# Window attention and low-rank FFN on eight cores: head 1's P transposed by DMA, weights loaded in pieces, scores in halves of 320 columns

**Trace summary.** How to read it: one execution, slowest core, us unless ns; L and a number is a source line. 1 busy time by engine, 2 the same in 40 slices (tenths; PEclk the granted TensorE clock), 3 DMA queues, 4 the chain that set the end, 5 groups by cost and what they waited for, 6 DMA issues and landing times.

```text
span 936.9 us, 18538 instructions; the slowest of 8 cores (934.1 to 936.9 us)
## 1 busy us (share of the span) xinstructions
PE 881.0 (94%) x6440; PEld 500.6 (53%) x6440; DVE 545.5 (58%) x1621; ACT 426.7 (46%) x927; POOL 36.5 (4%) x73
## 2 busy tenths in 40 slices
PE   3669999999999999999999999999899999997995
PEld 1434665656646556566665665656444455453442
DVE  1115766666676666666666666666764536536544
ACT  1225666665666656666556666566510322230000
POOL 3100000000000000000000000001000000000000
PEclk9988999999999999999999999999899999999998
DMA  8998638665093273445518317114979285003212
GB/s 137 162 155 150 79 66 139 91 98 96 7 137 62 36 96 55 88 52 91 97 16 127 73 24 142 29 69 79 206 155 227 43 147 90 1 1 134 89 48 90
DMA packets 22026, 86.36 MB, mean 92 GB/s; under 512 B 2672, under 2 KB 2672, under 8 KB 18864
## 3 DMA queue, kind: packets, MB, share of 16 engines
q0 software_dynamic: 9504, 53.51, 32.3%
q1 hardware_dynamic: 12432, 31.68, 17.6%
HBM read 125.91 MB, written 8.59 MB: 144 GB/s over the span
## 4 chain that ended last, share of the span: by engine, by line
PE 88%; DMA 6%; DVE 2%; issue 1%; ACT 1%; POOL 0%; DVEq 0%; SPq 0%; ACTq 0%; POOLq 0%
PE psP L385 17%; PE psP L356 16%; PE psP L369 12%; PE psT L457 9%; PE psS L617 6%; PE psP L504 6%; PE psS L504 6%; PE psS L405 5%; PE psP L617 5%; PE psP L484 4%; DMA sb<-gscr 3%; DMA sb<-xt 2%; DMA gscr<-sb 1%; PE psT L564 1%; PE psP L581 0%
## 5 line engine op out<-in xcount | busy, mean ns | idle before, releaser
L428 DVE CUSTOM_DVE_ANT_0 sb<-psS,sb 128x641 f32<-128x641 f32 (+4 forms) x256 | 171.5, 689 | 85.8 <-PE psS L405 65.8
L439 ACT ACTIVATE sb<-sb 128x641 bf16<-128x641 f32 x256 | 211.8, 832 | 19.9 <-DVE sb L428 15.8
L356 PE MATMUL psP<-sb 128*128 128x512 bf16 x768 | 185.3, 384 | 20.7 <-DMA sb<-xt 20.7
L385 PE MATMUL psP<-sb 128*128 128x256 bf16 x1536 | 186.8, 276 | 4.6 <-DMA sb<-wv 4.6
L473 ACT ACTIVATE sb<-psT 128x640 bf16<-128x640 bf16 x128 | 90.1, 704 | 219.7 <-PE psT L457 219.7
L385 PEld LDWEIGHTS psP<-sb 128*128 128x128 bf16 x1536 | 147.3, 99 | 25.2 <-issue 5.8
L369 PE MATMUL psP<-sb 128*128 128x512 bf16 x512 | 123.8, 384 | 0.0
L356 PEld LDWEIGHTS psP<-sb 128*128 128x128 bf16 x768 | 71.4, 99 | 94.2 <-issue 27.4
L457 PE MATMUL psT<-sb 128*128 128x128 bf16 x1280 | 115.2, 221 | 5.8 <-ACT sb L473 3.8
L421 DVE CUSTOM_DVE_ANT_0 sb<-psS,sb 128x512 f32<-128x512 f32 (+3 forms) x128 | 62.6, 489 | 99.5 <-PE psS L405 92.6
L457 PEld LDWEIGHTS psT<-sb 128*128 128x128 bf16 x1280 | 82.8, 98 | 60.4 <-issue 40.3
(11 more groups left out here) (100 smaller groups left out, 596.3 us busy)
## 6 DMA issues: line engine op xcount, KB each, us to landing
sb<-gscr SPq DMA_DIRECT2D x32, 320.0 KB, 5.9
sb<-wk POOLq DMA_DIRECT2D x16, 512.0 KB, 9.7
sb<-wv POOLq DMA_DIRECT2D x8, 1024.0 KB, 17.1
sb<-wq POOLq DMA_DIRECT2D x16, 512.0 KB, 11.2
sb<-gscr SPq DMA_DIRECT2D x32, 256.0 KB, 7.5
sb<-wo POOLq DMA_DIRECT2D x4, 2048.0 KB, 24.1
sb<-wt POOLq DMA_DIRECT2D x4, 2048.0 KB, 15.9
y<-sb SPq DMA_DIRECT2D x16, 512.0 KB, 3.2
```

The costliest lines, as they stand in the source:

```text
L356: tok = put("T", lambda t, i=i: t.matmul(bank_ap(bank, [1, 512]), b(WK[pr % 2] + i * 128, [1, 128]), b(XT[blk] + i * 512, [1, 512]), start ...
L385: tok = put("T", lambda t, i=i: t.matmul(bank_ap(bank, [1, 256]), b(XT[blk] + i * 512 + part * 128, [1, 128]), b(WV[g % 2] + i * 256, [1, ...
L428: ttr_last[pr] = ttr_tok[u, hh] = put("V", lambda v: v.tensor_tensor_reduce(out=f(sx + 2 * halo, [1, 641 - halo]), in0=p(psS[hh], halo, [1 ...
L439: e_tok[u, hh] = put("S", lambda s: s.activation(b(PB[u % 3 * 2 + hh], [1, 641]), f(SX[u % 2 * 2 + hh], [1, 641]), ACT.Exp, bias=f(st + 4 ...
```

**Timings so far.**

| | before |
|---|---|
| median of 3 runs | 939.73 us |
| the profiled execution: time, span | 938.47 us, 936.9 us |
| TensorE busy over the span | 881.0 us (94%) |
| VectorE, ScalarE busy | 545.5 us (58%), 426.7 us (46%) |
| 0 to 55 us: TensorE busy, clock, DMA share | 29.70 us, 0.94, 0.97 |
| 55 to 110 us | 46.52 us, 0.91, 0.80 |
| 200 to 300 us | 100.00 us, 1.00, 0.42 |
| 200 to 300 us: VectorE, ScalarE busy | 65.67 us, 61.70 us |
| 500 to 600 us | 100.00 us, 1.00, 0.40 |
| 660 to 720 us | 55.12 us, 0.94, 0.90 |
| 800 to 920 us | 112.76 us, 0.97, 0.16 |

**Reference program.**

```python
# x [1, 8192, 2048]; 32 heads of 64; window 512; blocks of 512 queries see the block before and their own
q, k, v = x @ Wq, x @ Wk, x @ Wv
scores = einsum('bnqhd,bnkhd->bhnqk', qb, kc) * 64 ** -0.5 + bias   # bias: difference of two Gaussians of distance
scores = where((dist >= 0) & (dist < 512), scores, -1e30)
m = maximum(scores.max(-1), sink)
p = exp(scores - m)
attn = (p @ vc) / (p.sum(-1) + exp(sink - m)) @ Wo
x = layernorm(x + attn)
base = x @ weight.T
w = top-2 of softmax(x @ router_w.T) over 8 experts, renormalised
low = sum over experts of w_e * (x @ lora_A[e].T) @ lora_B[e].T * 2      # rank 16, 128 columns for all experts
x = layernorm(x + base + low)
```

**Patch.** Head 1's P in pairs 1 to 14 goes by a DMA transpose from SBUF to SBUF, issued by SyncE after the normalisation, in place of five TensorE transposes and a VectorE copy. Head 1 has six P buffers and head 0 three (six in turn before), the f32 scores two in place of four. Of these pairs, P times V stands five steps after a block's last step, not three. The scores are two parts of 320 columns in place of 512 and 128. Weights (wk, wq, wv, wo) come in pieces of 512 columns with a token each, the GpSimd ring has 16 semaphores in place of 8, the iota stands ahead of most first loads, and pair 1's bias waits for the last piece of x. In the Wo part four groups in place of two are begun ahead; the FFN part has the transposes, routers and low-rank operands of tiles 4 to 7 earlier; the last tile's second norm is shared between VectorE and ScalarE.

```diff
 ENGINE_SEM = {"T": "sT", "V": "sV", "S": "sS", "G": "sG"}
-DMA_RING = {"Y": [f"dY{i}" for i in range(12)], "G": [f"dG{i}" for i in range(8)]}
+DMA_RING = {"Y": [f"dY{i}" for i in range(12)], "G": [f"dG{i}" for i in range(16)]}
 ALL_SEMS = list(ENGINE_SEM.values()) + DMA_RING["Y"] + DMA_RING["G"]
...
     VS = [take(3072) for _ in range(2)]
-    PB = [take(642) for _ in range(6)]
+    PB = [[take(642) for _ in range(3)], [take(642) for _ in range(6)]]
     PT = [[take(2560) for _ in range(2)] for _ in range(2)]
...
     HB = [[take(2 * 512) for _ in range(2)] for _ in range(2)]
-    SX = [take(2 * 642) for _ in range(4)]
+    SX = [take(2 * 642) for _ in range(2)]
     LATE2 = top[0]
...
     LNS = [take(2 * 32) for _ in range(8)]
-    DGP = SX[3]
+    DGP = SX[1]
     SETUP = PT[0][0]
...
     def load_wk(pr):
-        wk_tok[pr] = load_cast(WK[pr % 2], wk_in, pr * 128, NI * 128, 2048,
-                               after=[wk_done.get(pr - 2)])
+        wk_tok[pr] = [load_cast(WK[pr % 2] + 512 * j, wk_in, pr * 128, NI * 128, 512,
+                                after=[wk_done.get(pr - 2)], c0=512 * j) for j in range(4)]
 
     def load_wq(pr):
-        wq_tok[pr] = load_cast(WQ[pr % 2], wq_in, pr * 128, NI * 128, 2048,
-                               after=[wq_done.get(pr - 2)])
+        wq_tok[pr] = [load_cast(WQ[pr % 2] + 512 * j, wq_in, pr * 128, NI * 128, 512,
+                                after=[wq_done.get(pr - 2)], c0=512 * j) for j in range(4)]
 
     def load_wv(g):
-        wv_tok[g] = load_cast(WV[g % 2], wv_in, g * 128, NI * 256, 4096,
-                              after=[wv_done.get(g - 2)])
+        wv_tok[g] = [load_cast(WV[g % 2] + 512 * j, wv_in, g * 128, NI * 256, 512,
+                               after=[wv_done.get(g - 2)], c0=512 * j) for j in range(8)]
 
...
     load_wk(0)
-    load_wk(1)
-    load_x(0)
-    load_wv(0)
-    load_wq(0)
-    load_x(1)
     regs = {}
...
                                       allow_small_or_imprecise_dtypes=True), mark=True)
+    load_wk(1)
+    load_x(0)
+    load_wv(0)
+    load_wq(0)
+    load_x(1)
     load_x(2)
...
         after=[t_gh], dma=True) for k in range(2)]
-    t_pz = [vop(lambda v, k=k: v.memset(p(psS[k], 640, [1, 1]), 0.0)) for k in range(2)]
+    t_pz = [vop(lambda v, k=k: v.memset(p(psS[k], 192 + 640, [1, 1]), 0.0)) for k in range(2)]
 
...
 
-    def load_bias(pr):
+    def load_bias(pr, gate=None):
         for hh in range(2):
...
                 in_=bass.AP(g_dram, h * GW, [[1, 128], [1, 640]])),
-                after=[t_g[0], ttr_last.get(pr - 2)], dma=True)
+                after=[t_g[0], ttr_last.get(pr - 2), gate], dma=True)
             halo_tok[pr, hh] = put("Y", lambda y, h=h, pr=pr, hh=hh: y.dma_start(
...
                 in_=bass.AP(g_dram, (32 + h) * GW, [[1, 128], [1, 512]])),
-                after=[t_g[1], ttr_halo_last.get(pr - 2)], dma=True)
+                after=[t_g[1], ttr_halo_last.get(pr - 2), gate], dma=True)
 
...
                 b(XT[blk] + i * 512, [1, 512]), start=(i == 0), stop=(i == NI - 1)),
-                after=[wk_tok[pr], x_tok[blk][i // 4], bank_free[k]], mark=(i == NI - 1))
+                after=[wk_tok[pr][i // 4], x_tok[blk][i // 4], bank_free[k]], mark=(i == NI - 1))
             yield 512
...
                 b(XT[blk + 1] + i * 512, [1, 512]), start=(i == 0), stop=(i == NI - 1)),
-                after=[wq_tok[pr], x_tok[blk + 1][i // 4], bank_free[k]],
+                after=[wq_tok[pr][i // 4], x_tok[blk + 1][i // 4], bank_free[k]],
                 mark=(i == NI - 1))
...
                 b(WV[g % 2] + i * 256, [1, 256]), start=(i == 0), stop=(i == NI - 1)),
-                after=[wv_tok[g], x_tok[blk][i // 4], bank_free[k]], mark=(i == NI - 1))
+                after=[wv_tok[g][i // 2], x_tok[blk][i // 4], bank_free[k]], mark=(i == NI - 1))
             yield 256
...
             for hh in range(2):
-                c0, w = ((0, 512), (512, 128))[part]
+                c0, w = 320 * part, 320
                 s_tok[u, hh] = put("T", lambda t, hh=hh, c0=c0, w=w: t.matmul(
-                    p(psS[hh], c0, [1, w]),
+                    p(psS[hh], 192 + c0, [1, w]),
                     b(QT[pr % 2] + tile * 128, [1, 128], row=64 * hh, rows=64),
...
         st = STA[u % 4]
-        sx = SX[u % 2 * 2 + hh]
+        sx = SX[hh]
         halo = (4 - c) * 128 if n == 0 else 0
...
             first = put("V", lambda v: v.tensor_tensor_reduce(
-                out=f(sx, [1, halo]), in0=p(psS[hh], 0, [1, halo]),
+                out=f(sx, [1, halo]), in0=p(psS[hh], 192, [1, halo]),
                 in1=f(HB[pr % 2][hh], [1, halo]), scale=1.0, scalar=HUGE,
                 op0=ALU.add, op1=ALU.min, accum_out=f(st + 4 * hh, [1, 1])),
-                after=[s_tok[u, hh], halo_tok[pr, hh], e_tok.get((u - 2, hh))], mark=True)
+                after=[s_tok[u, hh], halo_tok[pr, hh], e_tok.get((u - 1, hh))], mark=True)
             ttr_halo_last[pr] = first
...
         ttr_last[pr] = ttr_tok[u, hh] = put("V", lambda v: v.tensor_tensor_reduce(
-            out=f(sx + 2 * halo, [1, 641 - halo]), in0=p(psS[hh], halo, [1, 641 - halo]),
+            out=f(sx + 2 * halo, [1, 641 - halo]), in0=p(psS[hh], 192 + halo, [1, 641 - halo]),
             in1=f(BI[pr % 2][hh] + 2 * halo, [1, 641 - halo]), scale=1.0, scalar=init,
...
             after=[s_tok[u, hh], bias_tok[pr, hh], sink_tok[pr, hh], first,
-                   e_tok.get((u - 2, hh))], mark=True)
+                   e_tok.get((u - 1, hh))], mark=True)
 
     ttr_tok = {}
+
+    def pslot(u, hh):
+        return PB[hh][u % (3, 6)[hh]]
+
+    def by_dma(u, hh):
+        return hh == 1 and 0 < steps[u][0] < 15
 
...
         e_tok[u, hh] = put("S", lambda s: s.activation(
-            b(PB[u % 3 * 2 + hh], [1, 641]), f(SX[u % 2 * 2 + hh], [1, 641]), ACT.Exp,
+            b(pslot(u, hh), [1, 641]), f(SX[hh], [1, 641]), ACT.Exp,
             bias=f(st + 4 * hh + 2, [1, 1]), scale=-1.0,
             accum_out=f(st + 8 + 2 * hh, [1, 1])),
-            after=[ttr_tok[u, hh], tr_tok.get((u - 3, hh))], mark=True)
+            after=[ttr_tok[u, hh], tr_tok.get((u - (3, 6)[hh], hh))], mark=True)
 
...
         for hh in range(2):
-            pb = PB[u % 3 * 2 + hh]
+            pb = pslot(u, hh)
             norm_tok[u, hh] = put("V", lambda v, hh=hh, pb=pb: v.tensor_scalar_mul(
...
                 after=[rec, e_tok[u, hh]], mark=True)
+            if by_dma(u, hh):
+                pr, n, c = steps[u]
+                pt_tok[u, hh] = tr_tok[u, hh] = put("Y", lambda y, hh=hh, pb=pb, n=n, c=c:
+                    y.dma_start_transpose(out=b(PT[n][hh] + c * 640, [128, 5], [1, 128]),
+                                          in_=b(pb, [1, 640])),
+                    after=[norm_tok[u, hh], pv_last.get((pr - 1, n))], dma=True)
 
...
             tr_tok[u, hh] = put("T", lambda t, k=k: t.transpose(
-                p(psT, k * 128, [1, 128]), b(PB[u % 3 * 2 + hh] + k * 128, [1, 128]),
+                p(psT, k * 128, [1, 128]), b(pslot(u, hh) + k * 128, [1, 128]),
                 b(IDB, [1, 128])), after=[norm_tok[u, hh], psT_free[0], t_id],
...
             b(WO[oc] + i * 512, [1, 512]), start=first, stop=last),
-            after=[wo_tok[oc], at_tok[i, t // 4], bank_free[k]], mark=last)
+            after=[wo_tok[oc][i], at_tok[i, t // 4], bank_free[k]], mark=last)
 
...
         rs = ln_scales(t, 1)
+        shift = None
+        if t == 7:
+            shift = put("V", lambda v: v.scalar_tensor_tensor(
+                out=f(ls + 58, [1, 1]), in0=f(ls + 48, [1, 1]), scalar=-1.0,
+                in1=f(ls + 56, [1, 1]), op0=ALU.mult, op1=ALU.mult), after=[rs], mark=True)
         for half in range(2):
-            tok = put("V", lambda v, half=half: v.tensor_scalar(
-                f(R1[t] + half * 2048, [1, 1024]), f(R1[t] + half * 2048, [1, 1024]),
-                f(ls + 48, [1, 1]), f(ls + 56, [1, 1]), ALU.subtract, ALU.mult),
-                after=[rs, stat_tok[t]], mark=True)
+            if t == 7 and half == 1:
+                tok = put("S", lambda s: s.activation(
+                    f(R1[t] + 2048, [1, 1024]), f(R1[t] + 2048, [1, 1024]), ACT.Identity,
+                    bias=f(ls + 58, [1, 1]), scale=f(ls + 56, [1, 1])),
+                    after=[shift, stat_tok[t]], mark=True)
+            else:
+                tok = put("V", lambda v, half=half: v.tensor_scalar(
+                    f(R1[t] + half * 2048, [1, 1024]), f(R1[t] + half * 2048, [1, 1024]),
+                    f(ls + 48, [1, 1]), f(ls + 56, [1, 1]), ALU.subtract, ALU.mult),
+                    after=[rs, stat_tok[t]], mark=True)
             out_tok.append(put("Y", lambda y, half=half: y.dma_start(
...
     def load_wo(oc, after=()):
-        wo_tok[oc] = load_cast(WO[oc], wo_in, oc * 128, NI * 512, 8192, after=after)
+        wo_tok[oc] = [load_cast(WO[oc] + 512 * j, wo_in, oc * 128, NI * 512, 512, after=after,
+                                c0=512 * j) for j in range(16)]
 
```

(27 more changed lines are left out.)

**Estimate beforehand.** The prediction took TensorE's own gapless stream to set the time between 110 and 660 us. Its terms, 31 + 5 + 4 + 3 - 3 = 40 us gained, gave 900 us, range 882 to 938 us.

**After the run.** Change in run time: -2.6%.

The kernel after takes 915.71 us (median of 4 runs) against 939.67 us before (median of 4): ratio 0.974, 95% interval 0.9722 to 0.9758. That is 24.0 us, or 2.6%, less. One of the four runs after fell in a slower state of the chip (1022.03 us, with one die at a lower clock) and stands in that median, while the three others took 914.27, 914.45 and 916.97 us, so differences against 915.71 us are good to about 1.5 us. The profiled execution took 914.45 us with a span of 912.9 us. The 915.71 us lie inside the stated range of 882 to 938 us; the forecast was a gain of 40 us.

A forecast was written before the change was run, and what follows sets the result against it.

The forecast's parts named there:

- The largest term: Pairs 1 to 14: 112 groups of five head 1 transposes leave TensorE's stream, 0.28 us each, 31 us gained.
- The DMA side: Pairs: a 160 KB transpose lands within four steps of slack (about 18 us), one going through every 4.6 us.
- The adverse case: Pairs: transposes one after another, 112 steps of 5.7 us instead of 4.84, about 1027 us; slower by over 0.2% given 0.17.
- The step that was costed wrongly on the pieces: Weight loads: pieces gain 3 us by a gapless last output product, lose 3 us to packets in the DMA-bound start.
- The start: Kernel start: iota no longer behind waiting DMA issues, bias table earlier, 5 us gained; more packets, 3 us lost.
- The stretch after the pairs: Last pair: weights in pieces let its output product start without a gap, 3 us gained.
- The FFN: FFN: low-rank operands made earlier against a 7.2 us wait, two transpose groups sharing one PSUM tile; 4 us gained.
- Halves of 320 columns: Scores in the pairs: halves of 320 leave the number of columns the same, 0 us.

**Why the prediction was right, and where its sum was off.**

The time fell from 939.7 to 915.7 us, as forecast in direction; of the 40 us forecast 24 came. The largest term and its mechanism were right. That nothing took it back is in part luck: the weights in pieces, which kept the transposes in time, were given no part in that.

**The main cause, 31.7 us.** The prediction said that TensorE's stream alone sets the time in the pairs, that a group of five transposes takes 0.28 us of it, and that 112 groups give 31 us. Pairs 1 to 14 took 542.0 us before and 510.3 us after, with TensorE without a gap in both. With head 1's transposes put back on TensorE and all else as in the kernel after, these pairs took 542.0 us and the kernel 947.65 us, 31.9 us more than the kernel after. So the whole gain is the TensorE transposes that a DMA now does; without them the rest of the change makes the kernel 8 us slower than before.

**The DMA side held, but only with weights in pieces.** The prediction compared a 160 KB transpose with a 320 KB bias load, which landed in 5.7 us before, and found that half its size fits within four steps, about 18 us. It did: on the slowest core the median one lands in 5.7 us and the longest in 21.6 us, and on no core does TensorE wait over 1.2 us for one. A landing of 21.6 us is over the 18 us counted and can still cost nothing: P times V starts five steps after the last step of a block of four, so the transposes of the block's first three steps have more slack. The comparison itself was lucky, as the bias load lands in 11.5 us in the kernel after. The adverse case (each transpose keeps the queue for 5.7 us, one after another, 1027 us) did not come. The landing time is indeed 5.7 us, but one is issued per step, every 4.6 us in the mean, so they overlap. By the hardware queue's share from 100 to 640 us (21.2% before, 47.6% after), an estimate of what one occupies is 0.264 x 540 / 112 = 1.3 us of all 16 engines, about 130 GB/s, if the bias loads cost the same in both. The Trainium skill (Advanced Engine Details and Errata, X-Bar Transpose (TRN2)) says that transpose DMAs are as fast as regular ones. With that the traces roughly agree for the same queue: in the kernel before, its bias loads moved 16.52 MB in 0.212 x 540 = 114 us of all engines, 144 GB/s. The rate of 350 to 400 GB/s that the section expects was not seen beside the other traffic of this kernel.

**The step that was costed wrongly on the pieces.** The prediction gave the loads in pieces 3 us gained for a gapless output product and 3 us lost at the start, and no part in the transposes. With all weights whole the kernel took 939.19 us: 23.5 us worse, with a wait of 24 to 26 us for a transposed P on every core, beside loads of 2 MB. With wo alone in pieces it still took 934.38 us. The pieces are what makes the transposes land in time. Beside the 2 MB loads the two queues passed the same number of packets (499 each in 25 us), 5.29 MB of weights and residuals against 0.12 MB of transposes. The loss at the start by pieces is about half of what was counted: over the eight cores pair 1's first scores start at 100.3 us in the median with pieces and at 99.1 us with whole weights. The Trainium skill (DMA: Bandwidth & Descriptors, Rules for kernel authors) asks for 128 partitions and at least 1 MiB per DMA for the most bandwidth. By that rule whole loads are the better ones, and per MB they are (5.9 us of all engines against 7.7); but the time went the other way, as what counts here is how long other transfers wait.

**The start, forecast 5 - 3 = 2 us, measured 2.2 us, by luck.** The forecast was the wait for the bias table shortened by 5 us, and 3 us lost to more packets. Between the slowest cores 2.2 us came, but between the medians of the eight cores only 0.3 us. The wait of TensorE for the bias table (6.5 us on the slowest core, 1.9 to 6.5 us over the eight) is gone, as the iota is issued at 4.4 us in place of 20.9. But the first scores come at 63.5 us in place of 56.2: with the DMA engines busy for 97% of the first 55 us before and 99% after, the bias loads, issued at 24 us in place of 36, stand among the loads of x. The wait was moved rather than removed. That the bias loads are what delays x was not tried alone.

**The stretch after the pairs, forecast 3 us gained, measured 7.7 us lost.** This is the largest miss. The prediction counted a start without a gap for the output product, as wo would arrive in time, and did not ask what the larger set of early groups needs besides wo. Of the four groups begun ahead the third adds to the residual of tile 2, whose load stands behind 32 pieces of wo on GpSimd and landed late; VectorE, in order, waited 12.4 us for it, with the bias step behind it, and TensorE 9.3 us. With four groups of tiles 0 and 1 in their place the kernel took 902.76 us, 13.0 us less; the stretch was then 5.4 us shorter than before.

**The FFN, forecast 4 us gained, measured 2.2 us lost.** The forecast took the waits for the low-rank operand as the gain, less something for two adjacent groups of transposes through one PSUM tile. The wait of 5.7 us for that operand went. But the adjacent groups cost four waits of 1.26 us for ScalarE, the low-rank operand behind them two more, and two products took 5.3 us in place of 3.6. TensorE's part of the stage became 3.4 us longer on the slowest cores (187.9 to 191.3 us), and with the old order alone it took 187.5 to 188.3 us again on all eight, with the kernel at 913.48 us. Behind TensorE's last product the span is 1.2 us shorter (10.3 to 9.1 us), where the last norm is now shared between VectorE and ScalarE; the prediction has no term for that, and it was not tried alone.

**Halves of 320 columns, forecast 0.** The scores of a step take 0.38 us in TensorE's stream before and after.

**What to carry to other kernels.**

Where TensorE runs without a gap, a transpose costs its time in the stream, and here moving it to a DMA gave exactly that back, as long as the longest landing that something waits for, not the median, stayed inside the slack. So look at the size of the packets that the other queue puts between, and cut large transfers into small pieces first. When a group of work is drawn forward, list every operand that its whole chain needs, the one that another, in-order engine adds later too, and see where that operand's load stands in its queue. A DMA's time to landing tells little of how long it occupies the engines: take the share of the queue for that. Compare a stage over all cores and not only on the slowest: here that turned a gain of 2.2 us at the start into 0.3, and made a loss in the FFN plain that the kernel's time could not show.

**What the runs showed of the hardware.**

- Cast loads in large DMAs can hold back transfers of another queue: transposes, landed in 4.1 us in the median, took up to 45.3 us beside loads of 2 MB. The two queues passed one packet each in turn there (499 and 499 from 640 to 665 us), of 10.6 KB and of 0.24 KB in the mean.
- With wo in pieces and wv whole, transposes took up to 32.2 us on two of eight cores, at the time of a single wv load of 1 MB, while the DMA engines were recorded as busy at 56 GB/s on core 0. On core 7 of the same execution like traffic passed at 175 to 198 GB/s. Why is open.
- A transpose of 128x640 bf16 from SBUF to SBUF makes 672 packets, about 244 bytes each.
- After 9.3 us of waiting TensorE came back at half its clock (0.50 granted from 648 to 654 us): five transposes took 0.69 us in place of 0.44, and the two steps with the wait took 13.5 us more than without it. In a wait of 26 us the granted clock was 0.50, that is 1.2 in place of 2.4 GHz. After only 1.26 us of waiting, the second such wait within 4 us, a product of 16 matmuls took 5.30 us in place of 3.62; from 810 to 816 us the granted clock was 0.72.
